# Normalisation and layer-norm root of the second sequence moved from VectorE to GpSimd in an attention and expert kernel

### What is the reference?

```python
# x: (16, 256, 128); 16 heads of 8; 8 routed experts and a shared one, inner size 256
y1 = einsum('bhts,bhsd->bhtd', att, v)          # head sums
y2 = einsum('bhts,tsd->bhtd', att, embv[rel])   # relative sums
y  = (y1 + y2) as (b, t, c)
x  = layernorm(x + y @ Wproj + bproj)
out = shared_expert(x)                          # silu(x Wg^T) * (x Wu^T) @ Wd^T
cw  = sigmoid(x Wr^T + rb), kept for the two largest of 8, else 0
for e in range(8): out = out + cw[..., e:e+1] * expert_e(x)
return layernorm(x + out)
```

### What does the change do?

The normalisation of sequence 1 is issued on GpSimd after `low(7)`. Of its first layer norm, residual, statistics and apply stay on VectorE, in other slots; the inverse root is computed on GpSimd after `low(12)`, in 12 operations. The projection of sequence 1 moves from expert 4 to expert 5. SyncE issues the return of the head sums before the spill of the relative sums, for both sequences.

```diff
-PROJECT_AT, TURN_AT = 4, 8
+PROJECT_AT, TURN_AT = 5, 8
+    ROOT_STEPS = 12
...
+        def normalise(ops, eng, n):
+            eng.wait_ge(y1_back[n], 32)
+            eng.wait_ge(y2_back[n], 4 * 16)
+            ops.tensor_tensor(turned_windows(yT2[n]), by_window(yT1[n]), turned_windows(yT2[n]),
+                              ALU.add).then_inc(ysum_done[n], 1)
+            eng.wait_ge(ysum_done[n], 1)
+            ops.tensor_tensor(by_window(yT1[n]), turned_windows(yT2[n]), by_window(rden[n]),
+                              ALU.mult).then_inc(yT_done[n], 1)
...
             spread_rden(1)
+            back_y1(1)
             spill_y2(1)
-            back_y1(1)
             back_y2(1)
...
+            def first_root():
+                w = ln[1]
+                pool.wait_ge(ln_stats, w.before(2))
+                nc.gpsimd.tensor_scalar(w.half, w.mean_var[:, :, 1], EPS, 0.5, ALU.add, ALU.mult).then_inc(ln_root, 1)
+                pool.wait_ge(ln_root, 1)
...
+                pool.wait_ge(ln_root, ROOT_STEPS - 1)
+                nc.gpsimd.tensor_tensor(w.root, w.half, w.root, ALU.mult).then_inc(ln_root, 1)
 
             for n in range(B * UNITS):
                 low(n)
+                if n == 2 * PROJECT_AT - 3:
+                    normalise(nc.gpsimd, pool, 1)
+                if n == 2 * PROJECT_AT + 2:
+                    first_root()
...
-                pe.wait_ge(yT_done, n + 1)
+                pe.wait_ge(yT_done[n], 1)
...
                 if c == 0:
-                    if at == 3 * PROJECT_AT - 1:
-                        normalise(1)
-                    first = at - (3 * PROJECT_AT + 1)
-                    if 0 <= first < 6:
-                        for step in range(2 * first, min(2 * first + 2, LayerNorm.STEPS + 2)):
-                            first_norm_step(1, step)
+                    if at == 3 * PROJECT_AT + 2:
+                        first_norm_step(1, 0)
+                        first_norm_step(1, 1)
+                    if at == 3 * PROJECT_AT + 3:
+                        first_norm_step(1, 2)
+                    if at == 3 * TURN_AT - 1:
+                        first_norm_step(1, LayerNorm.STEPS + 1)
                     if at == 3 * TURN_AT:
                         rows_lo(1)
```

More of the change, by code:

```diff
@@ L333, in attention_and_experts @@
         ln_chain = sem("ln_chain")
+        ln_stats = sem("ln_stats_by_vector")
+        ln_root = sem("ln_root_by_gpsimd")
         residual_done = sem("residual_done")
@@ L336, in attention_and_experts @@
         rden_done = sem("rden_done")
-        ysum_done = sem("ysum_done")
-        yT_done = sem("yT_done")
+        ysum_done = [sem("ysum_by_vector"), sem("ysum_by_gpsimd")]
+        yT_done = [sem("yT_by_vector"), sem("yT_by_gpsimd")]
         xpb_done = sem("xpb_done")
@@ L540, in _ @@
             spread_rden(0)
+            back_y1(0)
             spill_y2(0)
-            back_y1(0)
             back_y2(0)
@@ L612, in low @@
                                         ALU.subtract).then_inc(lo_done, 1)
+            def first_root():
[3 more added lines that the diff above has]
+                pool.wait_ge(ln_root, 1)
+                nc.gpsimd.tensor_scalar(w.root.bitcast(I32), w.half.bitcast(I32), -0.5, w.ROOT_BITS, ALU.mult,
+                                        ALU.add).then_inc(ln_root, 1)
+                pool.wait_ge(ln_root, 2)
+                nc.gpsimd.tensor_tensor(w.prod, w.half, w.root, ALU.mult).then_inc(ln_root, 1)
+                pool.wait_ge(ln_root, 3)
+                nc.gpsimd.tensor_tensor(w.square, w.prod, w.root, ALU.mult).then_inc(ln_root, 1)
+                pool.wait_ge(ln_root, 4)
+                nc.gpsimd.tensor_scalar(w.half, w.square, -5.0 / 3.0, None, ALU.add).then_inc(ln_root, 1)
+                pool.wait_ge(ln_root, 5)
+                nc.gpsimd.tensor_tensor(w.square, w.half, w.square, ALU.mult).then_inc(ln_root, 1)
+                pool.wait_ge(ln_root, 6)
+                nc.gpsimd.tensor_scalar(w.half, w.square, 1.25, None, ALU.add).then_inc(ln_root, 1)
+                pool.wait_ge(ln_root, 7)
+                nc.gpsimd.tensor_tensor(w.root, w.half, w.root, ALU.mult).then_inc(ln_root, 1)
+                nc.gpsimd.tensor_tensor(w.prod, w.half, w.prod, ALU.mult).then_inc(ln_root, 1)
+                pool.wait_ge(ln_root, 9)
+                nc.gpsimd.tensor_tensor(w.square, w.prod, w.root, ALU.mult).then_inc(ln_root, 1)
+                pool.wait_ge(ln_root, 10)
+                nc.gpsimd.tensor_scalar(w.half, w.square, -2.0 / 3.0, -1.5 ** 3, ALU.add, ALU.mult).then_inc(ln_root, 1)
+                pool.wait_ge(ln_root, ROOT_STEPS - 1)
+                nc.gpsimd.tensor_tensor(w.root, w.half, w.root, ALU.mult).then_inc(ln_root, 1)
             for n in range(B * UNITS):
                 low(n)
+                if n == 2 * PROJECT_AT - 3:
+                    normalise(nc.gpsimd, pool, 1)
+                if n == 2 * PROJECT_AT + 2:
+                    first_root()
         @block.tensor
@@ L1145, in invert @@
                 nc.vector.reciprocal(sums[n][:, :], sums[n][:, :]).then_inc(rden_done, 1)
[L1147 to L1154, removed]
             def first_norm_step(n, step):
@@ L1162, in first_norm_step @@
                 elif step <= LayerNorm.STEPS:
-                    layer_norm_step(nc, dve, ln_chain, n * ln[0].count(), xpb[n], lambda i: (residual_done, n + 1), ln[n],
-                                    step - 1)
-                else:
-                    layer_norm_apply(nc, dve, ln_chain, (n + 1) * ln[0].count(), acc[n], xpb[n], ln[n], x1_done)
+                    layer_norm_step(nc, dve, (ln_chain, ln_stats)[n], 0, xpb[n], lambda i: (residual_done, n + 1),
+                                    ln[n], step - 1)
+                else:
+                    layer_norm_apply(nc, dve, (ln_chain, ln_root)[n], (ln[n].count(), ROOT_STEPS)[n], acc[n], xpb[n], ln[n],
+                                     x1_done)
             def rows_lo(n):
@@ L1244, in _ @@
             invert(1)
-            normalise(0)
+            normalise(nc.vector, dve, 0)
             for step in range(LayerNorm.STEPS + 2):
```

### What does the profiler show before the change?

The page is one execution under the profiler, slowest core; times in us unless marked ns, Lnnn a source line. Parts: engine busy times, 40 slices in busy tenths (PEclk is TensorE's granted clock), DMA queues, the critical chain, the costliest instruction groups (busy, mean ns, idle before and its releaser), DMA issues.

```text
span 120.8 us, 4253 instructions; the slowest of 8 cores (115.2 to 120.8 us)
## 1 busy us (share of the span) xinstructions
PE 100.1 (83%) x1378; PEld 80.9 (67%) x1378; DVE 84.3 (70%) x238; ACT 67.4 (56%) x236; POOL 50.0 (41%) x57
## 2 busy tenths in 40 slices
PE   5799688969689819999997999973995899999930
PEld 5576567959455517767764668963984799999810
DVE  5283989898759002578575645777888779999962
ACT  4112366979738006199877143882644685866740
POOL 7100000000033019999700089982543656674810
PEclk9999999999999985999999999999999999999997
DMA  2752662389934996175364133780000000000101
GB/s 65 159 37 42 165 155 62 92 193 233 356 78 137 289 341 203 44 190 59 25 201 189 14 137 87 194 68 0 8 0 3 8 0 0 0 5 3 49 3 43
DMA packets 17766, 11.90 MB, mean 98 GB/s; under 512 B 11216, under 2 KB 16720, under 8 KB 17104
## 3 DMA queue, kind: packets, MB, share of 16 engines
q1 hardware_dynamic: 17312, 8.08, 29.4%
q0 software_dynamic: 432, 3.54, 8.8%
HBM read 8.76 MB, written 2.85 MB: 96 GB/s over the span
## 4 chain that ended last, share of the span: by engine, by line
PE 59%; DVE 14%; issue 12%; DMA 7%; SPq 3%; ACT 2%; DVEq 1%; ACTq 0%
PE TB L735 7%; PE S L751 4%; PE S L712 4%; PE TB L771 3%; PE S L771 3%; PE S L701 3%; DMA wkv<-in_Wkv 3%; PE S L918 2%; PE S L714 2%; PE S L921 2%; PE S L920 2%; PE TB L894 2%; PE TB L896 2%; PE TB L895 2%; DMA y2d<-z 2%
## 5 line engine op out<-in xcount | busy, mean ns | idle before, releaser
L611 POOL TENSOR_TENSOR quads<-qbd,quads 128x256 f16<-128x256 f32 x36 | 23.9, 674 | 14.5 <-ACT quads L1049 14.3
L966 ACT ACTIVATE prob<-S,nmax 128x256 f32<-128x256 f32 (+15 forms) x64 | 23.5, 386 | 10.3 <-DVE nmax L1119 9.9
L1119 DVE TENSOR_REDUCE nmax<-S 128x2 f32<-128x512 f32 (+15 forms) x32 | 13.6, 434 | 11.8 <-PE S L717 11.8
L1049 ACT ACTIVATE quads<-qbd 128x256 f16<-128x256 f32 x36 | 14.9, 414 | 10.7 <-DVE qbd L1256 10.2
L735 PE MATMUL TB<-ident,prob 128*128 128x128 f32 x96 | 15.2, 281 | 1.4 <-ACT prob L966 1.2
L583 POOL DMA_DIRECT2D w<-in_Wup x2 | 1.2, 616 | 31.8 <-DMA evw<-in_evrows 31.8
L966 ACT ACTIVATION_READ_ACCUMULATOR prob<-S,nmax 128x1 f32 x64 | 13.8, 216 | 0.0
L918 PE MATMUL S<-wdnh,quads 128*128 128x128 f16 x64 | 11.6, 219 | 1.6 <-DVE qbd L1271 1.5
L894 PE MATMUL TB<-xTh,wuph 128*128 128x256 f16 x44 | 12.0, 273 | 0.0
L896 PE MATMUL TB<-xTh,wupl 128*128 128x256 f16 x44 | 12.0, 272 | 0.0
L895 PE MATMUL TB<-xTl,wuph 128*128 128x256 f16 x44 | 12.0, 272 | 0.0
(11 more groups left out here) (152 smaller groups left out, 272.8 us busy)
## 6 DMA issues: line engine op xcount, KB each, us to landing
w<-in_Wup POOLq DMA_DIRECT2D x2, 1152.0 KB, 10.4
w<-in_Wdn POOLq DMA_DIRECT2D x1, 1152.0 KB, 6.9
q2rep<-qd SPq DMA_DIRECT2D x1, 1024.0 KB, 8.9
evw<-in_evrows SPq DMA_DIRECT2D x1, 1024.0 KB, 11.7
y1d<-z SPq DMA_DIRECT2D x2, 512.0 KB, 6.4
y2d<-z SPq DMA_DIRECT2D x8, 128.0 KB, 2.2
q2rep<-qd SPq DMA_DIRECT2D x1, 512.0 KB, 5.3
quads<-q_by_channel SPq DMA_DIRECT2D x4, 64.0 KB, 2.9
```

Of the source, the lines that this page charges most:

```text
L611: nc.gpsimd.tensor_tensor(hidl[n % KEPT][:, :], hid[n % HELD][:, :], hidh[n % KEPT][:, :], ALU.subtract).then_inc(lo_done, 1)
L966: last = nc.scalar.activation(prob[:, PB[g]:PB[g] + W2], bank(o, n)[:, 256 * a:256 * a + W2], ACT.Exp, bias=nmax[:, g:g + 1], accum_out=su ...
L1049: nc.scalar.activation(hidh[n % KEPT][:, :], hid[n % HELD][:, :], ACT.Copy).then_inc(hi_done, 1)
L1119: nc.vector.tensor_reduce(nmax[:, 2 * j:2 * j + 2], bank(o, n)[:, :].rearrange("p (a w) -> p a w", a=2)[:, :, 0:W2], AX.X, ALU.max, negate ...
```

### How fast was the old version?

| what | value |
|---|---|
| time, median of 3 | 123.26 us (122.93 to 126.45) |
| profiled execution's own time | 122.39 us |
| its span on the slowest core | 120.8 us |
| PE busy | 100.1 us (83%) |
| DVE busy | 84.3 us (70%) |
| ACT busy | 67.4 us (56%) |
| POOL busy | 50.0 us (41%) |
| sequence 1's relative sums copied out of PSUM (L1140) end | 74.66 us |
| their last piece back from DRAM | 81.85 us |
| transpose of sequence 1's normed rows (L801) starts | 93.63 us |
| first expert of sequence 1 (L894) starts | 95.10 us |

### What did the forecast say?

VectorE was taken as the limit between 78 and 92 us; taking 4 to 5 us off it, partly lost because GpSimd joins the path, was to save about 1.6 us, giving 121.6 us, range 120.0 to 123.3 us.

### Did it help?

The edit cost 1.7% of the run time.

| | before | after |
|---|---|---|
| time, median of 4 | 123.09 us | 124.78 us |
| profiled execution's span | 120.8 us | 123.0 us |
| DVE busy | 84.3 us | 81.5 us |
| POOL busy | 50.0 us | 53.7 us |
| first expert matmul of sequence 1 | 95.10 us | 95.75 us |

The ratio of the times is 1.0169, 95% interval 1.0087 to 1.0250: slower, though whether by 2% is open.

The account below looks back on a forecast made before the run.

Parts of the forecast that it names:

- VectorE is the limit between 78 and 92 us, and relieving it helps: Around the change, VectorE, not TensorE (3.9 us open), sets the pace; the change takes 4 to 5 us off VectorE.
- Normalised sums at 84.2 us: After subtraction 7 (about 82.4 us), two GpSimd operations of 0.7 to 0.8 us give sequence 1's normalised sums at 84.2 us.
- Subtraction 12 ends near 87.4 us: On GpSimd, subtraction 12 ends near 87.4 us, after projection, residual and statistics end near 86.5 us.
- Twelve steps, about 4 us: Sequence 1's root on GpSimd: 12 steps of 0.19 us, each dependent start 0.15 us later, about 4 us, ending at 91.4 us.
- The way to a slower kernel: Root steps of 0.6 us instead of 0.34 put the restart at about 96.8 us and the time at 124.9 us.
- Apply at 92, restart near 93.5 us: After the root at 91.4 us, VectorE's apply at 92; transpose, split and restart of sequence 1's experts near 93.5 us.
- What is saved before the restart reaches the end, as TensorE is full from there: TensorE is full from 100 us on, so time saved before sequence 1's experts begin (95.10 us) should reach the end.
- The earlier return of the head sums saves nothing: Returning the head sums earlier gains nothing in sequence 1's attention inputs, because the relative sums land last.

### Why was the prediction wrong?

The forecast was 121.6 us, 1.6 us faster; the kernel became 1.7 us slower (ratio 1.0169, 1.0087 to 1.0250). The main cause is the inverse root on GpSimd, in its place behind subtraction 12 (the low part of unit 12). It ends so late (92.60 us) that VectorE stands 2.58 us before the apply and TensorE 3.1 us before the transpose of the second sequence's rows. On all eight cores 3.4 us at half clock go with that wait; on six they lie almost wholly behind the restart of the experts, where TensorE is the limit, on two in part. Of the 2.2 us by which the slowest core's span grew, 1.6 us lie behind the restart, about 0.4 us between the first expert matmul and the restart, and the rest ahead of the experts. With the root alone put back on VectorE the kernel took 0.9889 of the time before (0.9823 to 0.9955), so the root's move costs about 2.8% (1.0169 / 0.9889) and outweighs what the rest gains. Point by point:

- *VectorE is the limit between 78 and 92 us, and relieving it helps.* Right in part. Its busy time from 86 to 92 us fell from 5.54 to 3.09 us, and with the normalisation on GpSimd and the projection an expert later, but the root on VectorE, the restart of the experts came 1.4 us earlier than before (20.55 against 21.97 us behind the first expert matmul, medians of the cores). But most of that gain is TensorE's shorter wait at the projection, 1.3 instead of 2.6 us. That fits the projection's being asked an expert later, when TensorE has done two more units; no run moves the projection alone. What was to come off VectorE was also put too high: the root's steps take 2.35 us in the kernel before, not about 3, and the busy time fell by 2.8 us in all.
- *Normalised sums at 84.2 us.* Right: the second operation on GpSimd ended at 84.23 us and the projection started at 84.37 us.
- *Subtraction 12 ends near 87.4 us.* Wrong by 1.3 us: it ended at 88.68 us. It waits for the high part from ScalarE (87.46 us), which stands in order behind the SiLU of unit 13, and that unit's matmuls stand behind the projection. Five subtractions of about 0.65 us back to back from 84.2 us come to 87.4 us, so the sum seems to have treated them as a backlog to be worked off; by then they were waiting for products. The statistics, expected near 86.5 us, were ready at 86.99 us and had to wait for the subtraction. Issued after subtraction 11, the same root let the restart come 1.33 us earlier, and the kernel took 0.9945 of the time before (0.9900 to 0.9990).
- *Twelve steps, about 4 us.* Right: 3.83 us, a step of 0.19 to 0.22 us and 0.15 us to the next. The way to a slower kernel that the prediction named, steps of 0.6 us, didn't happen; that its 124.9 us lies near the measured 124.78 us is chance.
- *Apply at 92, restart near 93.5 us.* Wrong: 93.93 and 95.75 us. The root ended 1.2 us late, and the apply took 1.22 us where the sum leaves 0.6, with GpSimd's delayed subtractions running at the same time. The kernel before already shows 1.10 us for it.
- *What is saved before the restart reaches the end, as TensorE is full from there.* This is the step that failed in kind. The prediction took the rest after the restart for a constant. It was 25.67 us in the kernel before, but 27.17 us in the kernel after, as the granted clock was 0.51 from 96.1 to 99.5 us. It foresaw that VectorE would stand for up to 2 us and did not ask how long TensorE would stand by it, nor what its clock would do. With TensorE's wait filled by 48 matmuls on zeros, and the root as late as ever, the rest was 25.66 to 25.69 us on every core: the clock's share is 1.5 us. The ratio fell from 1.0169 to 1.0090 (1.0043 to 1.0137); these intervals overlap, but the mean span of all cores in all executions fell by 1.44 us.
- *The earlier return of the head sums saves nothing.* The traces agree, without a run of its own: the issue moved from 76.58 to 74.25 us, but the issues of the relative sums' return, which come last, end at 80.2 us before and 80.4 us after, with the experts starting 0.25 us later.

The Trainium skill, "TensorE: Matmul & The Clock Gate", section "What's actually happening", says that the throttled state is the default and activity releases it. The traces agree: 24 matmuls in 3.40 us behind the wait, 44 when the wait was filled.

### What carries over to other kernels?

Moving small steps off a busy engine costs a wait if their chain ends after that engine comes to need it: reckon from the point at which the helper's queue really reaches the chain, not from the helper's busy share. Then look at TensorE's waits as a list: 2.6, 1.5 and 0.6 us became 3.1, 1.3 and 0.3 us, the same sum, but one long wait right ahead of a stretch in which TensorE is the limit cost 1.5 us more through its clock. Such a wait can be shortened or filled with matmuls; both helped here. Where another engine is the limit it may cost less, as on two cores of the kernel before, but no run moved a wait there.

### What did the runs show of the hardware that was not expected?

- Whether a wait brings the half clock differs from core to core. In front of the transpose, where all eight cores wait alike, a wait of 3.1 us did it on eight cores, one of about 1.8 us on three, one of 1.25 us on one. At the projection of the kernel before, waits of 2.58 to 3.40 us did it on four cores, and waits of 2.56 to 2.73 us did not on the other four. It cost up to 1.6 us behind the restart. In the kernel before, where VectorE was the limit, two of the four cores that met it restarted at most 0.25 us later than the quickest.
- The half clock can set in after work has resumed: on the slowest core the transpose began at 94.08 us and the clock fell at 96.1 us. Over the eight cores it fell between 0.3 us before and 2.0 us after the start of the transpose.
- VectorE's apply of two 128x128 pieces took 0.60 us while GpSimd was idle (in the kernel with the root on VectorE, where GpSimd had nothing to do from 89.73 to 92.53 us) and 1.22 us beside its subtractions; in the kernel before it took 1.10 us, with one subtraction beside it. The Trainium skill, "SBUF — State Buffer", section "SBUF: two separate sides", states that GpSimd and VectorE, the latter in some of its instructions, share a port pair which one instruction holds to its end. The trace agrees in that the apply doubled, but no run here tells whether the apply is such an instruction or which one held the pair.
